# W_out loaded ahead of its stage, and the attention weights split in pieces by ScalarE and VectorE

## The edit

`W_out` moves to a buffer that is live during the recurrence, over the place that the attention's `probs` will have later, and its load is issued by the first step of the recurrence, right after the load of `x_raw` and before that of the first coefficients `kc`. The GpSimd block of `merge` goes. The 20 pieces of the attention weights (five weights, four pieces of 128x512 each) are rounded by ScalarE and their rests made by VectorE, one piece after the activation's split in each chunk of quads 1 and 2 and in four chunks of quad 3. Four quads are unrolled instead of two.

```diff
                     sp.dma_start(x_raw[:], d["xT"][0]).then_inc(raw_loaded, 16)
+                    sp.dma_start(k["Wout"][0][:], d["Wout"]).then_inc(k["wout_loaded"], 16)
...
-        w_raw, w_low = m.twice("w_raw", "w_low", [P, DC, D])
+        w_raw, w_low = k["Wout"]
...
-            step(0)
-            step(1)
-            with engine.Fori(2, NQ - 1) as q:
+            for q in range(4):
+                step(q)
+            with engine.Fori(4, NQ - 1) as q:
                 step(q)
             step(NQ - 1)
+
+        def pieces(q, c):
+
+            at = DC * (q - 1) + c if isinstance(q, int) else -1
+            return [(at, at // KC, at % KC)] if 0 <= at < KC * len(attention_weights) else []
...
-            sp.dma_start(w_raw[:], d["Wout"]).then_inc(s["wout_loaded"], 16)
...
-        @block.gpsimd
-        def _(pool):
-            pool.wait_ge(s["weights_loaded"], 16 * len(attention_weights))
-            for i, (src, (high, raw, low)) in enumerate(attention_weights):
-                nc.gpsimd.tensor_tensor(high[:].rearrange("p c n -> p (c n)"), raw[:].rearrange("p c n -> p (c n)"),
-                                        over(k["powers"][:, 3:4], [P, KC * D]), ALU.mult).then_inc(s["weight_high"], 1)
-                pool.wait_ge(s["weight_high"], i + 1)
-                nc.gpsimd.tensor_tensor(low[:], raw[:], high[:].bitcast(F32), ALU.subtract).then_inc(s["weight_low"], 1)
...
                     rest(q, c)
+                    for at, i, chunk in pieces(q, c):
+                        high, raw, low = attention_weights[i][1]
+                        dv.wait_ge(s["weight_high"], at + 1)
+                        nc.vector.tensor_tensor(low[:, chunk], raw[:, chunk], high[:, chunk].bitcast(F32), ALU.subtract).then_inc(s["weight_low"], 1)
...
-                    act.wait_ge(s["wout_loaded"], 16)
+                    act.wait_ge(k["wout_loaded"], 16)
...
                     split(q, c)
+                    for at, i, chunk in pieces(q, c):
+                        high, raw, low = attention_weights[i][1]
+                        if at == 0:
+                            act.wait_ge(s["weights_loaded"], 16 * len(attention_weights))
+                        nc.scalar.activation(high[:, chunk], raw[:, chunk], ACT.Copy).then_inc(s["weight_high"], 1)
...
-        probs = m.sb("probs", [P, 2, 4, 4 * S])
+        probs = k["probs"]
...
+        with nc.sbuf_tensor("probs", [P, 2, 4, 4 * S], F32) as k["probs"]:
+            pass
+        k["Wout"] = m.twice("Wout_raw", "Wout_low", [P, DC, D])
+        k["wout_loaded"] = m.sem("wout_loaded")
```

More of the change, by code:

```diff
@@ L984, in merge @@
         sums = [m.ps(f"sums{b}", [P, D]) for b in range(4)]
-        names = """wout_loaded wout_high wout_low weights_loaded weight_high weight_low yT_ready z_ready z_split sum_ready x2_done
+        names = """wout_high wout_low weights_loaded weight_high weight_low yT_ready z_ready z_split sum_ready x2_done
             rows_ready rows_copied rows_out scale_kept""".split()
```

## The program it belongs to

```python
# x (64, 128, 512); W_out (512, 1024); q, k, v, w, u weights (512, 512)
_, ys = jax.lax.scan(step, h0, (Ad, Bd, xn, Cm))        # the recurrence over 128 positions
y = ys + D * xn
x = x + y * silu(gate) @ W_out.T                         # the W_out stage
...
q, k, v = xs @ q_weight.T, xs @ k_weight.T, xs @ v_weight.T   # xs: x styled and normalised
out = softmax(q @ k.T * scale) @ v
x = x + out @ w_weight.T + v @ u_weight.T                # with row and column factors
```

## Where the time went without the edit

| what | value |
|---|---|
| time, median of three runs | 3791.94 us (3787.96 to 3793.8) |
| profiled execution | 3789.0 us, span 3787.4 us |
| TensorE matmul busy, whole span | 3527.4 us (93%) |
| VectorE busy, whole span | 2867.5 us (76%) |
| GpSimd busy, whole span | 1620.9 us (43%) |
| mean granted TensorE clock | 0.971 of full speed |
| 2199 to 2480 us (quads after the fourth): TensorE busy | 279.12 of 281 us |
| 2083 to 2119 us: TensorE busy, GpSimd busy | 28.27 and 34.73 of 36 us |

### Profiler output for the unedited kernel

One profiled execution on the slowest core, in us unless ns is written; L12 is line 12 of the kernel. 1 busy time (PEld: TensorE's weight loads), 2 busy tenths in 40 slices (PEclk: granted clock), 3 DMA queues, 4 the chain that ended last, 5 costly groups with the idle time before them and its releaser, 6 DMA issues. The chain is left out here.

```text
span 3787.4 us, 63995 instructions
## 1 busy us (share of the span) xinstructions
PE 3527.4 (93%) x21992; PEld 2199.5 (58%) x21992; DVE 2867.5 (76%) x3425; ACT 1434.5 (38%) x3671; POOL 1620.9 (43%) x1323
## 2 busy tenths in 40 slices
PE   6999994599999999999998999979999999999997
PEld 5767763333333333333334788867777777777776
DVE  6898886699999999999997655546555565555654
ACT  3887875111111111111111112235555555555554
POOL 0888887266566666666663300012222222221221
PEclk9999996699999999999998999989999999999999
DMA  2454545578888888888886676633233232232321
GB/s 97 174 187 169 182 172 219 110 183 191 187 187 201 187 187 190 186 187 202 185 189 244 210 255 249 239 107 103 84 89 102 88 103 81 90 102 88 101 67 55
DMA packets 296204, 589.85 MB, mean 156 GB/s; under 512 B 62208, under 2 KB 111984, under 8 KB 278128
## 3 DMA queue, kind: packets, MB, share of 16 engines
q1 hardware_dynamic: 243312, 487.05, 47.1%
q10 hardware_dynamic: 47616, 83.91, 7.3%
q0 software_dynamic: 5120, 16.78, 1.1%
HBM read 399.88 MB, written 187.70 MB: 155 GB/s over the span
## 5 line engine op out<-in xcount | busy, mean ns | idle before, releaser
L923 DVE CUSTOM_DVE_ANT_0 sc_state<-sc_state,sc_bx_ps,sc_kc 128x1024 f32<-128x1024 f32 x1016 | 1285.1, 1340 | 8.6 <-PE sc_bx_ps L852 7.3
L880 PE MATMUL sc_y_ps<-sc_state,sc_c_cols 128*32 128x512 f32 x4088 | 545.5, 606 | 1.8 <-POOL sc_c_cols L822 1.8
L852 PEld LDWEIGHTS sc_bx_ps<-sc_x_rows,sc_b_rows 48*128 48x128 bf16 x2048 | 98.1, 92 | 649.3 <-DVE sc_state L923 386.7
L852 PE MATMUL sc_bx_ps<-sc_x_rows,sc_b_rows 48*128 48x512 bf16 x2048 | 400.3, 388 | 35.2 <-POOL sc_b_rows L814 32.1
L955 ACT ACTIVATE sc_gate<-sc_gate_ps 128x512 f32<-128x512 f32 x128 | 76.7, 599 | 935.7 <-issue 855.7
L1555 ACT ACTIVATE at_probs<-at_scores,at_less 128x128 f32<-128x128 f32 x1024 | 363.5, 402 | 83.1 <-DVE at_less L1666 83.1
L319 DVE SCALAR_TENSOR_TENSOR fr_conv<-fr_xr_ps,conv_w,fr_conv 128x508 f32<-128x508 f32 (+2 forms) x384 | 283.7, 742 | 56.8 <-ACT fr_conv L375 46.9
L1299 POOL TENSOR_TENSOR scales<-scales,at_x 128x512 f32<-128x512 f32 x64 | 81.2, 1269 | 501.5 <-DVE scales L1686 501.5
L814 POOL TENSOR_TENSOR sc_b_rows<-sc_b_rows,sc_mask 112x1024 bf16<-112x1024 bf16 x128 | 271.0, 2139 | 54.2 <-DMA sc_b_rows<-bparts 54.1
L1290 POOL TENSOR_TENSOR at_norm<-at_var,powers 128x1 f32<-128x1 f32 x64 | 41.5, 648 | 552.1 <-DVE at_var L1638 551.8
L1555 ACT ACTIVATION_READ_ACCUMULATOR at_probs<-at_scores,at_less 128x1 f32 x1024 | 247.7, 242 | 0.0
(11 more groups left out here) (270 smaller groups left out, 7510.1 us busy)
## 6 DMA issues: line engine op xcount, KB each, us to landing
sc_x_rows<-xparts SPq DMA_DIRECT2D x384, 256.0 KB, 7.5
xparts<-fr_parts SPq DMA_DIRECT2D x384, 128.0 KB, 1.7
xn<-fr_xn SPq DMA_DIRECT2D x64, 512.0 KB, 2.6
sc_dx<-xn SPq DMA_DIRECT2D x256, 128.0 KB, 9.0
gate<-sc_gate ACTq DMA_DIRECT2D x128, 256.0 KB, 6.2
y<-sc_y ACTq DMA_DIRECT2D x256, 128.0 KB, 4.4
me_y<-y SPq DMA_DIRECT2D x32, 1024.0 KB, 9.3
me_gate<-gate SPq DMA_DIRECT2D x64, 512.0 KB, 7.1
```

The costliest lines, as they stand in the source:

```text
L852: mm = pe.matmul(bx_ps[g][:, dh * 512:(dh + 1) * 512], b_rows[rows, par, g, t], x_rows[rows, par, g, t * 512:(t + 1) * 512], start=True, s ...
L880: mm = pe.matmul(y_ps[t // 4][rows, :], c_cols[:, at_par, g, t], state[:, t % 2, g, dh * 512:(dh + 1) * 512], start=t % 4 == 0, stop=t % 4 ...
L923: op = nc.vector._custom_dve(bass.dve_ops.TENSOR_ADD_SAT, out=state[:, t % 2, g], in0=over(zero[:], [P, DI]) if n % NTB == 0 and t == 0 el ...
```

## A guess before measuring

The prediction took TensorE as the limit of the settled W_out stage, at 3.19 us a chunk. It summed 3791.9 - 14.5 - 5 + 4 + 1 to about 3777 us, 8 in 10 between 3769 and 3786.

## Timing with the edit

The edit hardly moved the run time (-0.35%).

The changed kernel took 3776.31 us (median of 7 runs, 3771.06 to 3779.21) against 3787.96 us for the kernel before in the same comparison (7 runs, 3785.85 to 3793.8). The ratio is 0.9965, with a 95% interval of 0.9954 to 0.9976, so 9 to 17 us less; the medians are 11.65 us apart. The profiled execution has a span of 3775.1 us, 12.3 us less than before.

What follows compares the result with a forecast made beforehand.

Steps and rivals of the forecast that it cites:

- 14.5 us on GpSimd: W_out stage, quads 0 to 2: GpSimd's split of the attention weights holds VectorE up; removing it wins some 14.5 us.
- the way to the other side: Slow chunks come from quad 1's loads sharing queues with 5 MB of weights, W_out delays the recurrence; near 3800 us.
- 5 us to W_out's earlier load: Start of the W_out stage: ScalarE's 8.03 us wait for the load goes, first y and gate become the limit; about 5 us won.
- 4 us for the 2 MB at the start of the recurrence: Start of the recurrence: W_out's bytes push coefficients and next blocks back, costing 0 to 6 us, counted as 4.
- 1 us for the new pieces: W_out stage: one more ScalarE and VectorE instruction per chunk costs 0 to 2 us at the quad borders, counted as 1.

## Review

### Why the prediction was right or wrong

The time came where it was forecast (3777 us; measured 3776.31), in part by luck: two terms of the sum were wrong by some 4 us each and cancelled. The forecast also started from 3791.94 us, while the kernel before took 3787.96 us beside the changed one, so the fall was 11.65 us between the medians where 14.9 were forecast.

The main cause of the gain is that GpSimd no longer holds VectorE up. While GpSimd split the attention weights, VectorE's subtraction that makes the rest of z took 1.9 to 3.9 us, ten times in a row, and the product, the rest and TensorE's matmuls are one chain, so TensorE was busy for only 28.27 of 36 us there. With the pieces on ScalarE and VectorE alone, and W_out's load left where it was, the W_out stage took 429.06 us instead of 439.63: 10.6 of the 15.4 us that the whole change took from the stage, 9.8 of them in the 13 chunks from the end of quad 0 to the fifth of quad 2. When GpSimd was given ten idle instructions on a tile of its own beside the whole change, the same subtraction rose to between 0.9 and 4.0 us again, those of the pieces to 4.1 us, and the stage from 424.27 to 442.20 us.

Step by step:

- The forecast put 14.5 us on GpSimd, the whole loss between quad 0 and quad 2. This step failed in size: with GpSimd out of the way and W_out at its old place, those 13 chunks still took 46.17 us where 41.5 is full pace. So 4.7 of the 14.5 us did not come back, because of the loads: TensorE waited 2.85 us for the first y of quad 1, queued behind 5 MB of weights, its matmuls then took 0.63 us instead of 0.39 for some 3 us, and GpSimd's delay had lain partly over that wait. The forecast named the loads only as the way to the other side, all or nothing; they kept a third. In the changed kernel that wait is TensorE's longest once the stage runs (4.58 us, and then 4 us at a mean granted clock of 0.57); with the weights loaded behind that y it vanished, the 13 chunks took 41.50 us and the stage 419.16.
- The forecast gave 5 us to W_out's earlier load. With that load moved alone the stage was 5.02 us shorter, and the kernel took 3785.33 us, ratio 0.9983 (0.9973 to 0.9994). Quad 0 itself ended 6 to 7 us earlier; part of it was spent on the wait for the next y. This term was right to within the scatter of about 1 us.
- The forecast charged 4 us for the 2 MB at the start of the recurrence. This step failed: the recurrence took 1332.80 us before and 1332.45 with the whole change, so no price shows. The reading of why comes from the traces and the program; no run put W_out ahead of `x_raw`. The coefficients did come later (VectorE's first step by 4.57 us, 3.1 of it beyond the lag that the execution already had), but the second block depends on loads that SyncE issues only once x_raw is split, and x_raw's load stands ahead of W_out. SyncE's next load after the coefficients went out at 732.00 us before and at 733.33 after, 1.33 us later, no more than the earlier lag of 1.49. So VectorE's wait ahead of the second block shrank from 3.16 to 1.75 us and took up the delay.
- The forecast charged 1 us for the new pieces. They cost nothing that shows: from the fifth chunk of quad 2 to the end, with eight of the twenty pieces still to come, the stage took 350.50 us, before 350.57; and with the weights loaded behind y the 13 chunks were at full pace with four pieces among them, and the rest, with sixteen, took 350.50 us again.

Together: forecast 14.5 + 5 - 4 - 1 = 14.5 us, 10.6 + 5.0 measured in the stage by the two parts alone and 15.4 by the whole change. Of that, 12.3 us reached the span of the profiled execution, as the rest of the program, with the same work, was 3 us longer in it. The guess that VectorE and GpSimd share an entrance to memory fits all the runs. The Trainium skill ("SBUF — State Buffer", section "Who interferes with whom") says that a VectorE instruction with two SBUF inputs contends with a GpSimd instruction that reads SBUF, and calls the port pair that the two share an exclusive lock; the trace agrees, in that the slow subtractions end some 0.55 us after GpSimd's instruction, a little less than their own 0.69 us, while VectorE's product of a PSUM tile stays at 0.68 us beside them.

### What to carry to other kernels

Before all of a stretch's loss is charged to one engine, look at what else waits there: a delay that is removed uncovers the one it lay over, here a load queued behind weights that nobody needed yet. Work moved from GpSimd to VectorE can be cheaper than its own duration suggests, when the VectorE chain beside it reads both operands from SBUF: here twenty pieces of 0.69 us cost nothing that shows. But with GpSimd kept about as busy as before, nothing of the gain was left (442.20 us in the stage, 439.63 before). A load moved to the start of another stage costs what it delays on that stage's chain, not its transfer: here the first step came 4.57 us later and the stage was no longer. It is worth looking for the load that the chain's second block hangs on and putting the new one behind it, though no run here tried the other order.
